# Eight-core graph network kernel: masked scores kept in PSUM, b1 moved out of the hidden copies, new stage orders

**Profiler page.** The page is one execution under the profiler, slowest core; times in us unless marked ns, Lnnn a source line. Parts: engine busy times, 40 slices in busy tenths (PEclk is TensorE's granted clock), DMA queues, the critical chain, the costliest instruction groups (busy, mean ns, idle before and its releaser), DMA issues. The chain is left out here.

```text
span 362.6 us, 9487 instructions; the slowest of 8 cores (361.1 to 362.6 us)
## 1 busy us (share of the span) xinstructions
PE 345.6 (95%) x2813; PEld 291.6 (80%) x2813; DVE 294.4 (81%) x1417; ACT 304.3 (84%) x762; POOL 232.3 (64%) x368
## 2 busy tenths in 40 slices
PE   8998899999999999999999999999999998999994
PEld 3765698898998998989999899888764447679994
DVE  6779899899999998999999999987675436447766
ACT  2778799899999999999999999996779955578774
POOL 7347898988889787898888987789610003700232
PEclk9999999999999999999999999999999999999997
DMA  3369665353563634637436354300007000000001
GB/s 94 80 159 219 186 166 136 79 127 89 118 157 100 155 88 118 156 87 167 108 99 163 96 125 103 73 2 4 1 2 231 0 0 2 0 3 1 0 2 58
DMA packets 19300, 32.22 MB, mean 89 GB/s; under 512 B 4017, under 2 KB 5426, under 8 KB 19122
## 3 DMA queue, kind: packets, MB, share of 16 engines
q1 hardware_dynamic: 19106, 31.43, 35.2%
q10 hardware_dynamic: 144, 0.20, 0.2%
HBM read 11.43 MB, written 0.52 MB: 33 GB/s over the span
## 5 line engine op out<-in xcount | busy, mean ns | idle before, releaser
L1484 ACT ACTIVATE work_a<-work_a 128x128 f32<-128x128 f32 x256 | 82.2, 409 | 0.9 <-DVE work_a L1649 0.8
L1649 DVE CUSTOM_DVE_ANT_0 work_a<-bank,mask 128x128 f32<-128x128 f32 x256 | 58.9, 286 | 0.6 <-issue 0.4
L1258 PE MATMUL bank<-w_l,work_a 128*128 128x128 f32 x384 | 52.2, 279 | 0.7 <-ACT work_a L1445 0.7
L1258 PEld LDWEIGHTS bank<-w_l,work_a 128*128 128x128 f32 x384 | 47.1, 191 | 1.1 <-ACT work_a L1445 0.8
L1571 DVE SCALAR_TENSOR_TENSOR probs_lo<-bank,probs_hi 128x512 f16<-128x512 f32 x64 | 43.6, 682 | 0.5 <-ACT probs_hi L1439 0.4
L1439 ACT ACTIVATE probs_hi<-bank 128x512 f16<-128x512 f32 x64 | 38.7, 605 | 2.9 <-PE bank L1267 2.8
L1267 PE MATMUL bank<-ident,work_a 128*128 128x128 f32 x256 | 39.1, 275 | 1.5 <-DVE probs_lo L1571 1.5
L1343 PE MATMUL bank<-k_head,q_pairs 128*128 128x256 f32 x240 | 38.1, 290 | 2.0 <-issue 1.8
L1343 PEld LDWEIGHTS bank<-k_head,q_pairs 128*128 128x128 f32 x240 | 32.8, 189 | 4.1 <-issue 2.6
L1445 ACT COPY work_a<-bank 128x384 f32<-128x384 f32 x64 | 31.2, 488 | 5.8 <-PE bank L1231 3.1
L1750 POOL TENSOR_TENSOR work_a<-work_a,neg_half_wide 128x4 f32<-128x4 f32 (+1 forms) x34 | 33.2, 977 | 2.7
(11 more groups left out here) (204 smaller groups left out, 1015.6 us busy)
## 6 DMA issues: line engine op xcount, KB each, us to landing
q_pairs<-q_parts SPq DMA_DIRECT2D x60, 128.0 KB, 2.3
k_head<-k_parts SPq DMA_DIRECT2D x60, 128.0 KB, 2.4
work_a<-in_xt SPq DMA_DIRECT2D x16, 256.0 KB, 3.8
work_a<-in_x SPq DMA_DIRECT2D x16, 256.0 KB, 4.0
k_head<-k_parts SPq DMA_DIRECT2D x60, 64.0 KB, 2.0
lstm_w<-in_lstm_w SPq DMA_DIRECT2D x1, 2048.0 KB, 10.3
out<-fin SPq DMA_DIRECT2D x2, 192.0 KB, 2.1
wqkv<-in_wqkv ACTq DMA_DIRECT2D x1, 192.0 KB, 3.6
```

What stands on the lines that cost most here:

```text
L1258: mm = pe.matmul(z_bank(y)[:, b * D:(b + 1) * D], agg3[:, b % 2, k * N:(k + 1) * N], w_l1[:, k, :], start=(k == 0), stop=(k == 2))
L1484: e = act.activation(scores[:, b % 2, cols], scores[:, b % 2, cols], ACT.Exp, bias=neg_max[:, b % 2, h:h + 1], scale=-1.0)
L1649: op = dve.tensor_tensor_reduce(scores[:, b % 2, cols], (S0, S1)[b % 2][:, cols], mask[:], -1.0, 3.0e38, ALU.add, ALU.min, neg_max[:, b % ...
```

**Old kernel.**

| | before |
|---|---|
| time, median of 3 | 366.23 us (364.86 to 366.44) |
| span of the profiled execution, slowest core (its time is not listed apart) | 362.6 us |
| spans of the eight cores | 361.1 to 362.6 us |
| TensorE matmul busy | 345.6 us, 95% |
| TensorE weight load busy | 291.6 us, 80% |
| VectorE busy | 294.4 us, 81% |
| ScalarE busy | 304.3 us, 84% |
| GpSimd busy | 232.3 us, 64% |

**Reference program.**

```python
# L0: attention of 4 heads of 32, masked by the adjacency
q, k, v = split(h @ W)
scores = einsum('bhid,bhjd->bhij', q, k) / sqrt(32) + where(adj == 0, -inf, 0.0)
x = layernorm(x + einsum('bhij,bhjd->bhid', softmax(scores), v))
# L1: three parts of adj, each with weights of its own
x = layernorm(x + sum_k(adj_k @ (x @ W1_k)) + bias)
# L2: normalised adjacency, an MLP of 256, batch norm over all 64 * 128 tokens
agg = A_hat @ x
h = relu(batchnorm(agg @ W1.T + b1, g1, be1))
x = layernorm(x + batchnorm(h @ W2.T + b2, g2, be2))
# L3: two graph convolutions, then LSTMs over windows of 1 to 4 nodes
x = layernorm(x + L3(x))
```

**Modification.** The maximum writes its masked output back to the score bank, and the exponential reads the bank and writes SBUF. The waits follow: the scores of batch b wait for the exponential of b-2 in place of its maximum, and the wait for the transposes of b-2 moves from the maximum to the exponential. The copies of the first MLP product no longer add b1; it enters the batch norm's mean term afterwards. The fill, turn and drain lists of the four engines are reordered, with the same stages. The tail lists of the last layer are only laid out on other lines.

```diff
         TURN_PE = (
-            ("attend", 1), ("neighbours", -3), ("aggregate", -5), ("scores", 4), ("scores", 5), ("transpose", 3),
-            ("attend", 2), ("queries", 2), ("scores", 6), ("keys", 2), ("aggregate", -4), ("attend", 3),
-            ("transpose", 4), ("mix", -5), ("scores", 7), ("aggregate", -3), ("hidden", -3), ("aggregate", -2),
-            ("transpose", 5), ("mix", -4), ("attend", 4), ("mix", -3), ("mix", -2), ("values", 2), ("transpose", 6))
+            ("attend", 1), ("neighbours", -3), ("scores", 4), ("aggregate", -5), ("scores", 5), ("transpose", 3),
+            ("attend", 2), ("queries", 2), ("keys", 2), ("mix", -5), ("aggregate", -4), ("attend", 3),
+            ("transpose", 4), ("scores", 6), ("aggregate", -3), ("hidden", -3), ("attend", 4), ("transpose", 5),
+            ("mix", -4), ("aggregate", -2), ("scores", 7), ("mix", -3), ("mix", -2), ("transpose", 6), ("values", 2))
         TURN_ACT = (
-            ("v_first", 1), ("probs_high", 2), ("exp", 3), ("v_second", 1), ("agg_high", -3), ("x1_high_0", -1),
-            ("x1_high_1", -1), ("probs_high", 3), ("sums_out", -5), ("exp", 4), ("q_high", 2), ("k_high", 2),
-            ("q_full", 2), ("sums_out", -4), ("probs_high", 4), ("exp", 5), ("sums_out", -3), ("exp", 6),
-            ("hidden_out_0", -3), ("probs_high", 5), ("sums_out", -2), ("hidden_out_1", -3), ("x2_apply", -2))
+            ("probs_high", 2), ("v_first", 1), ("exp", 3), ("v_second", 1), ("agg_high", -3), ("x1_high_0", -1),
+            ("exp", 4), ("sums_out", -5), ("probs_high", 3), ("q_high", 2), ("k_high", 2), ("q_full", 2),
+            ("sums_out", -4), ("probs_high", 4), ("exp", 5), ("x1_high_1", -1), ("sums_out", -3),
+            ("hidden_out_0", -3), ("hidden_out_1", -3), ("probs_high", 5), ("exp", 6), ("sums_out", -2),
+            ("x2_apply", -2))
...
@@ bn_apply_dve
-            dve.wait_ge(bn_mean[at], 1)
+            dve.wait_ge(bn_mean[at], 1 if at == MLP2 else 2)
@@ hidden_sums
-            bn_sums_dve(dve, k, bn_stats1[:, k, :, :].rearrange("p g s -> p (g s)"), zero_wide[:, 0:1])
+            bn_sums_dve(dve, k, bn_stats1[:, k, :, :].rearrange("p g s -> p (g s)"), bn1p[:, 0, k:k + 1])
+            dve.wait_ge(bn_mean[k], 1)
+            dve.tensor_tensor(bn_tmp[:, k:k + 1], bn_tmp[:, k:k + 1], bn1p[:, 0, k:k + 1], ALU.add).then_inc(bn_mean[k], 1)
@@ scores_of
-                        need(pe, score_max, b - 1)
+                        need(pe, exp_done, b - 1)
...
-                    need(pe, score_max, b - 1)
+                    need(pe, exp_done, b - 1)
@@ hidden_out
-                        act.activation(wide[k][:, pc.wide_cols], src[:, pc.cols], ACT.Identity,
-                                       bias=bn1p[:, 0, k:k + 1]).then_inc(h_out, 1)
+                        act.copy(wide[k][:, pc.wide_cols], src[:, pc.cols]).then_inc(h_out, 1)
@@ exp
                     need(act, score_max, b + 1)
+                    need(act, pt_mm, b - 1)
                     for h in range(HEADS):
                         cols = slice(h * N, (h + 1) * N)
-                        e = act.activation(scores[:, b % 2, cols], scores[:, b % 2, cols], ACT.Exp,
+                        e = act.activation(scores[:, b % 2, cols], (S0, S1)[b % 2][:, cols], ACT.Exp,
                                            bias=neg_max[:, b % 2, h:h + 1], scale=-1.0)
@@ masked_max
-                    need(dve, pt_mm, b - 1)
                     carry_waits(b % GB)
                     for h in range(HEADS):
                         cols = slice(h * N, (h + 1) * N)
-                        op = dve.tensor_tensor_reduce(scores[:, b % 2, cols], (S0, S1)[b % 2][:, cols], mask[:],
+                        op = dve.tensor_tensor_reduce((S0, S1)[b % 2][:, cols], (S0, S1)[b % 2][:, cols], mask[:],
                                                       -1.0, 3.0e38, ALU.add, ALU.min, neg_max[:, b % 2, h:h + 1])
```

More of the change, by code:

```diff
@@ new lines, in build @@
+            ("exp", 4), ("sums_out", -5), ("probs_high", 3), ("q_high", 2), ("k_high", 2), ("q_full", 2),
+            ("sums_out", -4), ("probs_high", 4), ("exp", 5), ("x1_high_1", -1), ("sums_out", -3),
+            ("hidden_out_0", -3), ("hidden_out_1", -3), ("probs_high", 5), ("exp", 6), ("sums_out", -2),
+            ("x2_apply", -2))
+        TURN_DVE = (
+            ("max", 0), ("agg_low", -4), ("hidden_stats_1", -5), ("attention_scale", -2), ("attention_out", -2),
+            ("probs_low", -1), ("max", 1), ("k_low", 1), ("attention_scale", -1), ("second_sum", -3),
+            ("probs_low", 0), ("attention_out", -1), ("max", 2), ("x2_stats", -3), ("attention_scale", 0),
+            ("x2_moments", -3), ("attention_out", 0), ("x1_stats", -1), ("probs_low", 1), ("max", 3),
+            ("x1_moments", -1), ("hidden_stats_0", -4), ("probs_low", 2), ("attention_scale", 1), ("v_left", 1),
+            ("attention_out", 1))
@@ L370, in build @@
         TURN_POOL = (
-            ("x1_low_0", -2), ("x1_low_1", -2), ("xt_high", 2), ("x1_biased", -3), ("q_low", 1), ("first_sum", -1),
-            ("xt_low", 2), ("x2_rstd", -3), ("x1_rstd", -1), ("x1_apply", -1), ("v_third", 1))
+            ("x1_low_0", -2), ("x1_biased", -3), ("xt_high", 2), ("q_low", 1), ("x1_low_1", -2), ("first_sum", -1),
+            ("x2_rstd", -3), ("xt_low", 2), ("x1_rstd", -1), ("x1_apply", -1), ("v_third", 1))
         FILLED, DRAINED = 5, G - 2
@@ L377, in build @@
             ("keys", 0), ("queries", 0), ("scores", 0), ("values", 0), ("scores", 1), ("keys", 1), ("queries", 1),
[L378 to L396, removed]
@@ L397, in build @@
-            ("transpose", 22))
-        FILL_ACT = (
[L399 to L417, removed]
@@ L440, in build @@
-        FILL_POOL = (
-            ("xt_high", 1), ("xt_low", 1), ("split_adjacency", 0), ("q_low", 1), ("v_third", 0), ("degree_power", 0),
-            ("xt_high", 2), ("xt_low", 2), ("q_low", 2), ("late_split", 0), ("v_third", 1), ("xt_high", 3),
-            ("xt_low", 3), ("first_sum", 0), ("x1_rstd", 0), ("x1_apply", 0), ("q_low", 3), ("xt_high", 4),
[6 rows of a table removed]
+            ("scores", 2), ("transpose", 0), ("values", 1), ("anorm_t", 0), ("attend", 0), ("transpose", 1),
+            ("scores", 3), ("keys", 2), ("attend", 1), ("transpose", 2), ("queries", 2), ("transpose", 3),
@@ new lines, in build @@
+            ("scores", 4), ("attend", 2), ("scores", 5), ("row_bias", 0), ("values", 2), ("transpose", 4),
+            ("attend", 3), ("scores", 6), ("transpose", 5), ("attend", 4), ("scores", 7), ("queries", 3),
+            ("attend", 5), ("transpose", 6), ("keys", 3), ("scores", 8), ("transpose", 7), ("attend", 6),
+            ("values", 3), ("scores", 9), ("transpose", 8), ("attend", 7), ("scores", 10), ("aggregate", 0),
+            ("transpose", 9), ("attend", 8), ("scores", 11), ("keys", 4), ("queries", 4), ("aggregate", 1),
@@ new lines, in build @@
+            ("transpose", 10), ("mix", 0), ("attend", 9), ("aggregate", 2), ("scores", 12), ("mix", 1),
+            ("transpose", 11), ("aggregate", 3), ("attend", 10), ("mix", 2), ("scores", 13), ("mix", 3),
+            ("attend", 11), ("transpose", 12), ("aggregate", 4), ("values", 4), ("scores", 14), ("transpose", 13),
+            ("aggregate", 5), ("mix", 4), ("scores", 15), ("attend", 12), ("aggregate", 6), ("transpose", 14),
+            ("queries", 5), ("mix", 5), ("scores", 16), ("neighbours", 0), ("attend", 13), ("transpose", 15),
@@ new lines, in build @@
+            ("mix", 6), ("aggregate", 7), ("attend", 14), ("scores", 17), ("keys", 5), ("mix", 7), ("attend", 15),
+            ("transpose", 16), ("aggregate", 8), ("hidden", 0), ("scores", 18), ("aggregate", 9), ("transpose", 17),
+            ("values", 5), ("attend", 16), ("scores", 19), ("aggregate", 10), ("transpose", 18), ("mix", 8),
+            ("attend", 17), ("mix", 9), ("scores", 20), ("neighbours", 1), ("queries", 6), ("aggregate", 11),
+            ("mix", 10), ("attend", 18), ("transpose", 19), ("keys", 6), ("scores", 21), ("mix", 11), ("scores", 22),
@@ new lines, in build @@
+            ("transpose", 20), ("attend", 19), ("aggregate", 12), ("hidden", 1), ("aggregate", 13),
+            ("transpose", 21), ("attend", 20), ("mix", 12), ("aggregate", 14), ("values", 6), ("scores", 23),
+            ("mix", 13), ("transpose", 22), ("mix", 14))
+        FILL_ACT = (
+            ("k_high", 0), ("weights_high", 0), ("q_high", 0), ("v_first", 0), ("exp", 0), ("v_second", 0),
+            ("q_high", 1), ("k_high", 1), ("q_full", 1), ("probs_high", 0), ("exp", 1), ("v_first", 1),
+            ("probs_high", 1), ("exp", 2), ("probs_high", 2), ("exp", 3), ("v_second", 1), ("q_high", 2),
+            ("q_full", 2), ("probs_high", 3), ("k_high", 2), ("exp", 4), ("probs_high", 4), ("exp", 5),
+            ("v_first", 2), ("probs_high", 5), ("exp", 6), ("v_second", 2), ("q_full", 3), ("q_high", 3),
```

(90 more changed lines are left out.)

44 lines of the change are left out of this document (removed), and 75 rows, old and new, of tables (DRAIN_DVE, DRAIN_POOL, FILL_POOL, TAIL_ACT).

**Estimate beforehand.** The prediction took TensorE as the bound, with only its waits to win: 1.8 us over 12 turns plus 0.8 us in fill and drain, 366.2 - 2.6 = 363.6 us, range 359.5 to 367.0; faster 0.55, same 0.29, slower 0.16.

**Effect.** Slower: a run takes 2.6% more time than it did.

The changed kernel takes 375.29 us (median of 4 runs, 374.39 to 375.82), the kernel before 365.94 us in the same comparison: ratio 1.0257, 95% interval 1.0235 to 1.0279. It is slower by 2.6%. In some executions the cores of one half of the chip ran at a lower clock and took longer; every time from here on is a median without those.

A forecast was written before the change was run, and what follows sets the result against it.

The forecast's parts named there:

- TensorE is the fullest engine, so only its waits can be won: Steady part: TensorE busy 49.28 us of 50; the change can win only its waits and part of the fill.
- The new orders: Reordered stage lists: they have to leave room for the longer hold and spread the scores out accordingly; no cost given.
- a gain of 0.15 us per turn: TensorE in the turns: it gets back 0.15 us of each turn, 1.8 us in all.
- 12 turns: Count of turns used for TensorE's gain of 0.15 us each, and for the slower case's 0.3 us each.
- The longer hold of the score banks: Scores wait for the exponential of b-2: about 1.5 us more, in a two-batch cycle of some 7.5 us.
- The other side that the prediction named: TensorE, in order, stops at the scores for the exponential, 0.3 us per turn: 369.8 us; slower given 0.16.
- ScalarE's savings: Exponential 409 to 378 ns, 7.9 us; 30 hidden copies 697 to 608 ns, 2.7 us; 10.6 us, not the bound.
- Writing to PSUM should cost nothing visible.: VectorE's masked maximum, 286 ns per 128 elements into SBUF; a 256-element reduction reading and writing PSUM takes 401.
- Off the end: One 128x1 addition on VectorE, beside the rsqrt on GpSimd, was to lie off the end.

**Why the prediction was wrong.**

The forecast was 363.6 us, slightly faster; the kernel took 375.29 us against 365.94, slower by 2.6%.

**The main cause.** The new stage lists lose the time. With them alone, and every operation and wait as before, the kernel takes 377.29 us against 365.6, 11.7 us more, and its turn, the repeated list for one group of four batches, grows from 14.87 to 15.64 us. They lengthen a loop that closes once per turn: ScalarE applies the second layer norm, then makes high halves of the probabilities; VectorE makes the low halves from them and takes its list down to the moments of the next second norm; GpSimd turns these into scale and shift; ScalarE applies the norm. The new list of ScalarE puts the exponential of a later batch and one more copy ahead of the second of these high halves. That half is finished 5.89 us after the norm before the change, 0.52 us ahead of VectorE's need, and 7.34 us after it with the new lists alone, where VectorE waits 0.25 us for it. In the changed kernel it is 7.20 us, and VectorE starts 0.03 us later. From there to the next norm the turn is as long as before (8.46 and 8.49 us). How much each list and each place is worth was not run; with four places of two lists put back together the kernel took 373.51 us and VectorE's own list held the turn at 15.65 us. That the turn hangs on this loop is shown by GpSimd's part of it: with one operation there 0.82 us shorter, and nothing else touched, the changed kernel took 368.19 us, 7.1 us less. Of the 11.0 us between the two profiled executions 3.0 were lost in the fill, 5.6 in eight turns and 2.5 behind them.

**"TensorE is the fullest engine, so only its waits can be won": the step that failed.** It was 49.28 us of 50 busy before, and 49.21 in the same window of the slower kernel. A busy share that stays at 98 to 99% while the turn grows from 14.87 to 15.72 us, and while the window's matmuls fall from 481 to 464, does not say what bounds it. The Trainium skill, Perfetto Trace Analysis, "Per-instruction lifecycle", says that the profiler estimates where a matmul ends; no run here shows the true end. The sign of the real bound stood in the profile before: ScalarE idle for 5.3 us ahead of the second norm, 4.8 of them until GpSimd had the norm's shift, and VectorE's list almost without a gap from the low half to the moments.

**The new orders were priced at nothing.** The prediction took them as a means of leaving room for the longer hold, with a gain of 0.15 us per turn behind them. This is the missing term of the sum: with the new lists alone a turn is 0.77 us longer. The sum also counted 12 turns, where the repeated list runs nine times (groups 5 to 13 of 16); that would have changed it by less than 1 us.

**The longer hold of the score banks.** The prediction set about 3 us of maximum and exponential against a cycle of some 7.5 us and called it room enough if the orders suit. They matter more than that sounds: with the lists of before, the wait for the exponential alone took the kernel to 405.83 us, with 34.0 us of TensorE idle at the scores. In the changed kernel that idle time is 3.9 us. The other side that the prediction named, TensorE stopping at the scores for 369.8 us, has the right sign and the wrong mechanism.

**ScalarE's savings.** Forecast right and worth little. The exponential fell from 409 to 375 ns (378 expected), the hidden copies from 697 to 623 (608 expected): 256 x 34 ns + 30 x 74 ns = 10.9 us, 10.6 expected. ScalarE's busy time fell by 8.9 us and its idle time ahead of the second norm rose from 5.3 to 13.8. Two batches' exponentials do lie on the branch of the loop that ScalarE holds, and yet with the new lists held fixed the cheaper operations left the turn as it was: 15.64 us without them, 15.72 with them. They brought the second high half forward by 0.14 us only, as ScalarE then waits 0.25 us in place of 0.10 for the part of v that VectorE makes, and the dearer maxima behind it took 0.22. The 2.0 us that operations and waits of the change are worth together (377.29 - 375.29) came in the fill and behind the turns.

**"Writing to PSUM should cost nothing visible."** Wrong for VectorE. The maximum went from 0.21 to 0.25 us from start to start in three of the four operations of a batch, and a reduction with another operation was no fair stand-in for it. With the maximum written to SBUF, the masking left out and all else as in the changed kernel, VectorE was busy for 7.9 us less. But little of that reached the end: the time was 373.87 us, 1.4 us less and within the intervals, because only the maxima behind the second high half count while ScalarE's list holds the loop; the turn was 15.51 us.

**b1 and the 128x1 addition.** "Off the end" was wrong. The addition stands ahead of the first activation of the MLP, and nothing hides it. The first of the batch norm's sums on VectorE and that activation, before and after:

```profile
268.79 0.57 DVE L550 BATCH_NORM_AGGREGATE bn_fin<-bn_stats 128x2 f32<-128x96 f32 x1
...
270.82 0.82 ACT L617 ACTIVATE work_b<-wide,bn_fin 128x512 f32<-128x512 f32 x1 [1.43 <-DVE bn_fin L562]
```

```profile
279.48 0.57 DVE L553 BATCH_NORM_AGGREGATE bn_fin<-bn_stats 128x2 f32<-128x96 f32 x1
...
281.93 0.81 ACT L622 ACTIVATE work_b<-wide,bn_fin 128x512 f32<-128x512 f32 x1 [1.75 <-DVE bn_fin L565]
```

From the one to the other it takes 2.03 us before and 2.45 us after, and from the activation to the end of the kernel 91.8 and 91.7 us. With the new lists alone, without the addition, it is 2.02 us. So about 0.4 of the 2.5 us lost behind the turns are the addition. The part of b1 in the gain was not run alone.

**What to carry to other kernels.**

In a kernel whose engines run fixed lists in turns, look for the loop that closes once per turn before believing any busy share: start at an operation whose engine sits idle a little in every turn, and follow what released it through the lists until the same operation of the turn before. The parts add up to the turn whatever they are; the loop is the bound where each part begins as the one before it ends, with no idle time inside. Look for a second branch that arrives just before the last one, since shortening one alone wins only the distance between them. Then test it: make one operation in the loop shorter and see the turn follow. A cheaper operation pays only if it lies in the loop, and a new place in a list costs only if it lengthens it. A buffer that is held longer forces another order on everybody else (with the old one the hold cost 40 us here), so price the new order, not only the hold.

**What the runs showed of the hardware.**

VectorE's masked maximum over 128 columns, out to SBUF, in the kernel before (two neighbours of one batch):

```profile
110.49 0.28 DVE L1649 CUSTOM_DVE_ANT_0 work_a<-bank,mask 128x128 f32<-128x128 f32 x1
...
110.70 0.29 DVE L1649 CUSTOM_DVE_ANT_0 work_a<-bank,mask 128x128 f32<-128x128 f32 x1
```

and out to the PSUM bank that it reads, after:

```profile
114.35 0.33 DVE L1652 CUSTOM_DVE_ANT_0 bank<-bank,mask 128x128 f32<-128x128 f32 x1
...
114.60 0.33 DVE L1652 CUSTOM_DVE_ANT_0 bank<-bank,mask 128x128 f32<-128x128 f32 x1
```

0.21 against 0.25 us from start to start, with rows of 0.28 and 0.33 us. Into PSUM this holds for three of a batch's four operations; from the first to the second it is 0.21 us (114.14 to 114.35) as into SBUF. The read of the accumulator behind each of them, which writes 128x1 to SBUF in both kernels, rose with it from 83 to 144 ns. ScalarE goes the other way: the same exponential is 34 ns shorter when it reads PSUM instead of SBUF (409 to 375). The Trainium skill, VectorE: DVE Perf Modes, "Specifications", says that VectorE sits closer to SBUF and ScalarE closer to PSUM; both measured differences agree in their direction.

A power on a 128x4 tile took GpSimd 1.02 us, a multiplication of the same tile 0.20 us. On the loop this one difference was worth 7.1 us of the kernel's time.
